# Node tiles of a graph layer: h and the aggregate mixed on VectorE, both normalisations on ScalarE, h made later

**Profile.** One profiled execution on the slowest core, in us unless ns is written; L12 is line 12 of the kernel. 1 busy time (PEld: TensorE's weight loads), 2 busy tenths in 40 slices (PEclk: granted clock), 3 DMA queues, 4 the chain that ended last, 5 costly groups with the idle time before them and its releaser, 6 DMA issues.

```text
span 1580.8 us, 34765 instructions
## 1 busy us (share of the span) xinstructions
PE 1404.2 (89%) x9535; PEld 1055.2 (67%) x9535; DVE 1186.1 (75%) x4400; ACT 982.7 (62%) x2443; POOL 1190.6 (75%) x1223
## 2 busy tenths in 40 slices
PE   3634999999999999999999999999999999999987
PEld 3523777766766766677767667766777767667766
DVE  5789778777777877787777777777777777777754
ACT  4936666666666666666666666666666666666632
POOL 7778777777777777777777777777777777777774
PEclk8965999999999999999999999999999999999995
DMA  8821122222222222222222222222222222222221
GB/s 219 225 80 39 49 60 66 60 63 63 59 63 63 63 63 60 60 63 61 61 64 63 60 63 63 63 63 60 63 63 61 63 63 61 61 63 63 63 66 42
DMA packets 98756, 109.43 MB, mean 69 GB/s; under 512 B 25158, under 2 KB 79162, under 8 KB 98570
## 3 DMA queue, kind: packets, MB, share of 16 engines
q0 software_dynamic: 38816, 79.57, 19.4%
q1 hardware_dynamic: 59754, 27.67, 6.3%
HBM read 94.33 MB, written 12.82 MB: 68 GB/s over the span
## 4 chain that ended last, share of the span: by engine, by line
POOL 67%; issue 22%; DVE 6%; PE 3%; ACT 1%; DMA 1%; DVEq 0%; SPq 0%; POOLq 0%; ACTq 0%
POOL gh L510 67%; PE ps L581 1%; DVE blocks L1142 1%; DVE mem L1181 1%; DVE mem L1177 1%; DVE st L1113 0%; PE ps L572 0%; DVE ones_hot L1194 0%; DMA gh<-in_src_dram 0%; PE ps L555 0%; DVE hot_sum L1207 0%; DMA gh<-messages,idx 0%; DVE gh L1201 0%; ACT mem L831 0%; ACT blocks L781 0%
## 5 line engine op out<-in xcount | busy, mean ns | idle before, releaser
L510 POOL DMA_INDIRECT gh<-messages,idx x1149 | 1126.1, 980 | 351.8 <-issue 349.3
L853 ACT CAST blocks<-ps 128x396 f32 (+1 forms) x1344 | 679.3, 507 | 426.5 <-PE ps L676 369.3
L687 PE MATMUL ps<-mem,blocks 128*128 128x385 bf16 x3136 | 693.5, 327 | 0.0
L665 PEld LDWEIGHTS ps<-gh 128*128 128x128 f32 x2426 | 410.8, 195 | 195.1 <-DMA gh<-messages,idx 150.2
L665 PE MATMUL ps<-gh 128*128 128x64 f32 x2426 | 450.4, 269 | 60.6 <-DMA gh<-messages,idx 53.4
L676 PE MATMUL ps<-ones_hot 128*128 128x396 bf16 (+1 forms) x1344 | 422.5, 333 | 38.5 <-ACT blocks L853 23.6
L1194 DVE TENSOR_SCALAR ones_hot<-iota_r,key 128x396 bf16<-128x396 f16 (+1 forms) x1344 | 414.9, 334 | 1.5 <-PE ps L676 1.3
L687 PEld LDWEIGHTS ps<-mem,blocks 128*128 128x128 bf16 x3136 | 305.8, 98 | 148.1
L1215 DVE TENSOR_TENSOR nodes<-nodes,ps 128x128 f32 x203 | 58.3, 287 | 198.3 <-PE ps L665 187.8
L676 PEld LDWEIGHTS ps<-ones_hot 128*128 128x128 bf16 x1344 | 161.0, 120 | 63.1 <-DVE ones_hot L1194 43.3
L1207 DVE TENSOR_REDUCE hot_sum<-gh 128x64 f32<-128x384 f32 x203 | 161.8, 797 | 0.2
(11 more groups left out here) (199 smaller groups left out, 1569.9 us busy)
## 6 DMA issues: line engine op xcount, KB each, us to landing
gh<-messages,idx POOLq DMA_INDIRECT x1149, 2.5
nodes<-in_x_dram SPq DMA_DIRECT2D x95, 64.0 KB
out_dram<-nodes SPq DMA_DIRECT2D x95, 64.0 KB
mem<-in_x_dram SPq DMA_DIRECT2D x13, 448.0 KB
messages<-mem SPq DMA_DIRECT2D x12, 448.0 KB, 4.0
messages<-blocks SPq DMA_DIRECT2D x2, 448.0 KB, 3.1
mem<-in_x_dram,idx POOLq DMA_INDIRECT x54
gh<-in_src_dram SPq DMA_DIRECT2D x1, 768.0 KB
```

Source lines behind the costliest of these rows:

```text
L510: return nc.gpsimd.indirect_dma_start(out=gat[:, s % 4, k * D:(k + 1) * D], out_offset=None, in_=table, in_offset=bass.IndirectOffsetOnAxi ...
L665: last = nc.tensor.matmul(psS[s % 2], gat[:, s % 4, k * D:(k + 1) * D], hot[:, s % 4, k, :], start=k == 0, stop=k == n - 1)
L687: last = nc.tensor.matmul(psD, A[:, hi, 0:DCOL], parts[:, hi, 0:3 * D + 1], start=hi == 0, stop=hi == NT - 1)
L853: nc.scalar.copy(A[:, hi0:hi1, ds(at, DWIN)], psA[b % 2][:, 0:n].rearrange("p (i c) -> p i c", c=DWIN)).then_inc(taken, 1)
```

**Starting point.**

| | before |
|---|---|
| median of 3 runs | 1585.29 us |
| profiled execution: its time / its span | 1582.63 / 1580.8 us |
| PE busy | 1404.2 us (89%) |
| VectorE (DVE) busy | 1186.1 us (75%) |
| ScalarE (ACT) busy | 982.7 us (62%) |
| GpSimd (POOL) busy | 1190.6 us (75%) |
| chain that ended last | POOL 67%, "issue" 22%, DVE 6%, PE 3% |
| POOL waits from 300 to 1450 us | 275.8 us of "issue" in 905 gathers, at most 0.3 each; nothing else |
| PE waits for gathers, same stretch | 121.5 us (weight loads), 41.1 us (matmuls) |
| granted clock of TensorE, 300 to 1520 / 1540 to 1560 us | 1.00 / 0.50 |

**Computes.**

```python
h = jnp.maximum(_layernorm(x, axis=-1), 0.0)          # x: 12500 x 128, float32
msg = jax.nn.relu(h[src] @ W1a.T) @ W1b.T              # 212,500 edges, sorted by dst
sums = jax.ops.segment_sum(msg, dst, num_segments=n)
cnt = jax.ops.segment_sum(ones, dst, num_segments=n)
agg = layer_norm(sums / jnp.maximum(cnt, 1.0), ln1_g, ln1_b)
fx = layer_norm(h + (h - agg) * w, ln2_g, ln2_b)
y = x + jax.nn.relu(jnp.concatenate([fx, agg], axis=1) @ W2a.T) @ W2b.T
```

**Change tried.** The transpose of h, its copy to SBUF and the matmul with `diag_h` go. `diag_h` is spread once, before the main loop, into a matrix with the weights `1 + w` in every row. VectorE multiplies h by it and adds the result of the `diag_a` matmul. In both layer norms VectorE now makes only the small shift, and ScalarE applies scale and shift to the 128x128 tile. h is made in a tile's fifth tick in place of two ticks ahead of its first. The pipeline has 18 ticks for 16.

```diff
             turn_edges(dst_f, dst_turned)
+            pe.wait_ge(diag_set, 2)
+            nc.tensor.matmul(ps[:, 7, P:2 * P], ones[:, :], diag_h[:, :], start=True, stop=True).then_inc(w_spread, 1)
...
-            def turn_node_h(t, q, earlier=None):
-                nc.tensor.transpose(pT[q], hn[q], ident[:, :]).then_inc(u_hT, 1)
...
             def mix(t, q):
                 pe.wait_ge(u_aT, t + 1)
-                nc.tensor.matmul(pY[q], hT[q], diag_h[:, :], start=True, stop=False)
-                nc.tensor.matmul(pY[q], aT[q], diag_a[:, :], start=False, stop=True).then_inc(u_y, 1)
+                nc.tensor.matmul(pY[q], aT[q], diag_a[:, :], start=True, stop=True).then_inc(u_y, 1)
...
-            def keep_node_h(t, q, n):
-                act.wait_ge(u_hT, t + 1)
-                nc.scalar.copy(hT[q], pT[q]).then_inc(u_hTs, 1)
...
+            def scale_sum(t, q, n):
+                act.wait_ge(u_shift, t + 1)
+                nc.scalar.activation(z1[q], pSum[q], ACT.Identity, scale=small[:, q, 4:5],
+                                     bias=small[:, q, 0:1]).then_inc(u_z1, 1)
+
+            def scale_mix(t, q, n):
+                act.wait_ge(u_shift2, t + 1)
+                nc.scalar.activation(z2[q], mixed[q], ACT.Identity, scale=small[:, q, 6:7],
+                                     bias=small[:, q, 1:2]).then_inc(u_z2, 1)
...
-                    for t, o in nodes_at(p + 2):
-                        if o == 0:
+                    for t, o in nodes_at(p):
+                        if o == 5:
                             node_h(t, lane[t], turn[t])
...
                 dve.wait_ge(u_scale, t + 1)
-                nc.vector.tensor_scalar(z1[q], pSum[q], mv2[:, q, 0:1], small[:, q, 4:5],
-                                        ALU.subtract, ALU.mult).then_inc(u_z1, 1)
+                nc.vector.scalar_tensor_tensor(out=small[:, q, 0:1], in0=mv2[:, q, 0:1], scalar=-1.0,
+                                               in1=small[:, q, 4:5], op0=ALU.mult, op1=ALU.mult).then_inc(u_shift, 1)
+
+            def weigh_h(t, q, n):
+                dve.wait_ge(u_h, t + 1)
+                nc.vector.tensor_tensor(hn[q], hn[q], diag_h[:, :], ALU.mult).then_inc(u_hw, 1)
 
             def mix_stats(t, q, n):
+                dve.wait_ge(u_hw, t + 1)
                 dve.wait_ge(u_y, t + 1)
-                nc.vector.bn_stats(st3[:, q, :], pY[q])
+                nc.vector.tensor_tensor(mixed[q], hn[q], pY[q], ALU.add).then_inc(u_mixed, 1)
+                dve.wait_ge(u_mixed, t + 1)
+                nc.vector.bn_stats(st3[:, q, :], mixed[q])
...
-                nc.vector.tensor_scalar(z2[q], pY[q], mv3[:, q, 0:1], small[:, q, 6:7],
-                                        ALU.subtract, ALU.mult).then_inc(u_z2, 1)
+                nc.vector.scalar_tensor_tensor(out=small[:, q, 1:2], in0=mv3[:, q, 0:1], scalar=-1.0,
+                                               in1=small[:, q, 6:7], op0=ALU.mult, op1=ALU.mult).then_inc(u_shift2, 1)
...
+                            if o == 6:
+                                weigh_h(*at)
```

More of the change, by code:

```diff
@@ L131, in gnn_kernel @@
     T_LAST = begins(NP)
-    free = [start[t] + 15 for t in range(done[NP - 1] - 2, done[NP - 1])]
+    free = [start[t] + 17 for t in range(done[NP - 1] - 2, done[NP - 1])]
     free = dict(zip((done[NP - 1] % 2, 1 - done[NP - 1] % 2), free)) | {2: T_LAST, 3: T_LAST}
@@ L141, in gnn_kernel @@
         start[t] = max(free[lane[t]], after[t], start[t - 1] + 2)
-        free[lane[t]] = start[t] + 15
-    TICKS_ALL = start[NT - 1] + 16
+        free[lane[t]] = start[t] + 17
+    TICKS_ALL = start[NT - 1] + 18
     before = [None] * NT
@@ L147, in gnn_kernel @@
         before[t] = max((i for i in range(t) if lane[i] == lane[t]), default=None)
-        assert before[t] is None or start[t] >= start[before[t]] + 15
+        assert before[t] is None or start[t] >= start[before[t]] + 17
         assert t == 0 or start[t] > start[t - 1]
     def nodes_at(p):
-        return [(t, p - start[t]) for t in range(NT) if 0 <= p - start[t] < 16]
+        return [(t, p - start[t]) for t in range(NT) if 0 <= p - start[t] < 18]
     def sums_after(t):
@@ L235, in lane_buffers @@
                 [part(blocks, (2 * i + q) * D, D) for q in range(2)]
-        xn, hn, hT, z1, aT, z2, fT, hid, res = (lane_buffers(i) for i in range(9))
+        xn, hn, mixed, z1, aT, z2, fT, hid, res = (lane_buffers(i) for i in range(9))
         src_raw = part(gh, 0, EB, P).bitcast(I32)
@@ L353, in gnn_kernel @@
             sem(n) for n in ("e_var", "e_std", "e_rstd", "e_norm", "e_hs", "e_turned", "e_copied", "e_made", "e_msg"))
-        u_h, u_hT, u_hTs = sem("u_h"), sem("u_hT"), sem("u_hTs")
+        u_h, u_hw, u_mixed, u_shift, u_shift2, w_spread = (
+            sem(n) for n in ("u_h", "u_hw", "u_mixed", "u_shift", "u_shift2", "w_spread"))
         u_sums = sem("u_sums")
@@ L452, in _ @@
                 for t in range(NT):
-                    if start[t] + 20 > start[late] and (t == 0 or start[t - 1] + 20 <= start[late]):
+                    if start[t] + 22 > start[late] and (t == 0 or start[t - 1] + 22 <= start[late]):
                         sp.wait_ge(applied, 3 * NP)
@@ L605, in _, with sums @@
             nc.tensor.matmul(ps[0:1, 7, 0:1], ones[:, 0:1], hit[:, 13:14], start=True, stop=True).then_inc(bad_summed, 1)
-            pe.wait_ge(diag_set, 2)
             pe.wait_ge(flag_set, 1)
-            def turn_node_h(t, q, earlier=None):
-                pe.wait_ge(u_h, t + 1)
+            def sums(t, q, totals, counts, earlier=None):
                 if earlier is not None:
                     pe.wait_ge(u_res, earlier + 1)
-                nc.tensor.transpose(pT[q], hn[q], ident[:, :]).then_inc(u_hT, 1)
-            def sums(t, q, totals, counts):
-                pe.wait_ge(u_hTs, t + 1)
                 nc.tensor.matmul(pSum[q], totals, W1bT, start=True, stop=True)
@@ L708, in _ @@
                         q = lane[t]
-                        if o == 0:
+                        if o == 1:
                             if q > 1:
                                 pe.wait_ge(taken, NBUILD)
-                            turn_node_h(t, q, before[t])
-                        if o == 1:
                             count, side, first = sums_after(t)
@@ L716, in _ @@
                             at = t * P - first
-                            sums(t, q, acc[:, side, at:at + P], cnt[:, side, at:at + P])
-                        if o == 4:
+                            sums(t, q, acc[:, side, at:at + P], cnt[:, side, at:at + P], before[t])
+                        if o == 5:
                             turn_agg(t, q)
-                        if o == 6:
+                        if o == 7:
                             mix(t, q)
-                        if o == 9:
+                        if o == 11:
                             turn_fx(t, q)
-                        if o == 11:
+                        if o == 13:
                             hidden(t, q)
-                        if o == 13:
+                        if o == 15:
                             project(t, q)
@@ L752, in one_node @@
                 def one_node(t, q, earlier):
-                    turn_node_h(t, q, earlier)
                     pe.wait_ge(u_sums, 2 * t + 2)
-                    sums(t, q, acc[:, q, 0:P], cnt[:, q, 0:P])
+                    sums(t, q, acc[:, q, 0:P], cnt[:, q, 0:P], earlier)
                     for f in (turn_agg, mix, turn_fx, hidden, project):
@@ L934, in _ @@
                         at = t, lane[t], turn[t]
-                        if o == 0:
-                            keep_node_h(*at)
                         if o == 2:
                             std_sum(*at)
-                        if o == 5:
+                        if o == 4:
+                            scale_sum(*at)
+                        if o == 6:
                             scale_agg(*at)
-                        if o == 7:
+                        if o == 8:
                             std_mix(*at)
                         if o == 10:
+                            scale_mix(*at)
+                        if o == 12:
                             scale_fx(*at)
-                        if o == 12:
+                        if o == 14:
                             relu_hidden(*at)
@@ L974, in one_node @@
                 def one_node(t, q, n):
-                    for f in (node_h, keep_node_h, take_sums, std_sum, scale_agg, std_mix, scale_fx, relu_hidden):
+                    for f in (take_sums, std_sum, scale_sum, node_h, scale_agg, std_mix, scale_mix, scale_fx, relu_hidden):
                         f(t, q, n)
@@ L1014, in find_keys @@
                 nc.vector.tensor_copy(key[:, :], flat[:, 0:EB * P]).then_inc(dst_set, 1)
+                dve.wait_ge(w_spread, 1)
+                nc.vector.tensor_copy(diag_h[:, :], ps[:, 7, P:2 * P]).then_inc(diag_set, 1)
                 dve.wait_ge(idx_set, 1)
@@ L1305, in _ @@
```

(11 more changed lines are left out.)

**Effect.** New time over old: 0.997, so close to no change.

The changed kernel took 1579.59 us (median of 6 runs, 1577.28 to 1580.82) beside 1584.13 us for the kernel before (6 runs, 1581.39 to 1585.79). The ratio is 0.997, 95% interval 0.9958 to 0.9983: faster by 0.3%, where slower was forecast. The profiled executions took 1582.63 us before and 1579.32 us after, with spans of 1580.8 and 1577.4 us.

What follows compares the result with a forecast made beforehand. The prediction took GpSimd's gathers to bound the kernel up to the last one at 1562 us. It summed 1585.3 + 4.2 (multiply) + 0.5 (tail) = 1590.0 us, range 1586.0 to 1594.0.

Steps and rivals of the forecast that it cites:

- what bounds the kernel: From about 160 us to the last gather at 1562 us, the chain of waits runs through GpSimd's gathers alone.
- TensorE's saving: A transpose and two-pass matmul per node tile go, 86 us in all; this shortens waits for gathers, not the end.
- the longer pipeline: In the stretch up to the last gather, the longer pipeline does not move the end.
- the multiply's 4.2 us: One new VectorE multiply of h per tile, 27 us in 97 tiles, delays gathers by 4.2 us (2.5 to 7.5).
- what reaches a gather: VectorE work with SBUF operands, large copies and fills delay gathers, 0.18 to 0.28 us per microsecond; PSUM reads cost nothing.
- The tail: After the last gather one tile's latency counts: diag_h matmul goes, add and longer normalisations come, net +0.5 us.

**Why the prediction was wrong.**

**The main cause of the gain.** GpSimd's gathers set the end of this kernel, so it becomes faster mainly where a gather becomes shorter. An undelayed gather takes 0.942 us; what it takes above that is called its excess here. Once in a period VectorE shifts the sums and fills a stretch of them with zeros. Before the change an fp16 compare stood right behind that fill, and 14 gathers that started beside such a pair took about 1.30 us for 0.94, 5.2 us of excess in all. The change lengthens the pipeline of a node tile by two ticks. That puts the add of the residual, which reads PSUM, between the fill and the compare, and 13 of the 14 slow gathers vanish. Two runs show it. With one drain of VectorE behind the fill and nothing else changed, the old kernel took 1578.5 us beside 1584.65, a ratio of 0.9968 (0.9956 to 0.9980). With the residual one tick later, the compare again behind the fill and all else of the change kept, the new kernel took 1583.4 us beside 1584.65, a ratio of 0.9999 (0.9985 to 1.0013). The change itself has 0.997 (0.9958 to 0.9983). Over the profiles of both kernels and six variants, all 33 gathers beside a fill with the compare directly behind it took 1.06 us or more, and all 74 beside a fill with something between took 0.94 or 0.95 us.

**Right: what bounds the kernel.** The chain of waits was said to be the gathers alone up to about 1562 us, with TensorE's saving off it. The chain after is the same, GpSimd 67% and issue 22%. The saving was put at 86 us; TensorE's busy time fell by 15.2 us (1404.2 to 1389.0), and nothing was gained through it.

**The step that failed: the longer pipeline, put at nothing.** It was said not to move the end, as work off the chain, and stood in the sum with nothing. The prediction did not ask which VectorE instruction would come to stand beside which. The two ticks took away 4.6 us of excess beside fills (5.2 to 0.6). The sum also held all other excess fixed. That was 26.9 us in all before and 21.7 after: the excess beside the fp16 compare changed by -2.8 us, beside the shift's copy by -1.2, beside the one-hot compare by +3.5. These three change with the phase of VectorE against the gathers in every variant, and one profile each does not tell a lasting effect from chance; a kernel's runs differ by 3 to 9 us among themselves. Which instruction stands behind the fill is fixed by program order.

**The term that was mis-sized: the multiply's 4.2 us.** The new multiply of h, both operands in SBUF, was said to delay gathers by 4.2 us (2.5 to 7.5). It was sized by the excess of all gathers per microsecond of such instructions, 0.18 to 0.28. By that rate 27 us of it give 4.9 to 7.6 us, so 4.2 does not even follow from it. And the excess depends on where an instruction stands, not on how long all of them run. A multiply of 0.29 us delays a gather only where it began first and still runs 0.125 us into it. In the profile 33 gathers started during one of the 98 multiplies; their excess is at most 0.09 us each, 0.67 us in all. With the multiply cut to one column the kernel took 1580.7 us beside 1584.17, a ratio of 0.9981 (0.9969 to 0.9993), where even 2.5 us less would have brought 0.9955.

**Half right: what reaches a gather.** VectorE instructions with both operands in SBUF, large copies and fills were said to lengthen gathers, and those that read PSUM not to. A fill by itself costs nothing (0.94 us). The fp16 compare, which reads one tile from SBUF, was left out, and it is beside 95 delayed gathers before, with 8.1 us. For the one-hot compare, an fp32 tensor-tensor with both inputs in SBUF, it holds: where it began first and still runs 0.125 us into a gather, the gather is late by what is left of it from that instant, to the median 0.00 us in 126 cases. By the Trainium skill's page "SBUF — State Buffer", section "Who interferes with whom", VectorE and GpSimd share one pair of SBUF ports, and in a conflict whichever issues first keeps it for the whole instruction while the other blocks. The trace agrees where the compare is first. Where the gather is first, an fp16 compare waits (0.55 us in the run with the drain, for a median of 0.32), but a one-hot compare does not: those that start 0.1 to 0.2 us into a gather take 0.55 us, as elsewhere.

**The tail: right in kind, too small.** +0.5 us was forecast for the part behind the last gather; it was +1.8 (17.6 to 19.4 us). With the 5.2 us that the last gather ends earlier (1563.2 to 1558.0), that is the 3.4 us by which the spans of the two profiles differ. The chain of waits of the changed kernel there (start, us, what):

```profile
1557.05 3.64 DMA gh<-messages,idx
...
1560.73 0.69 PE ps L661 x2
1561.42 0.53 PE ps L637 x2
1561.95 0.44 PE ps L624 x2
...
1562.48 0.30 DVE nodes L1290
...
1563.39 0.30 ACT small L880
...
1564.07 0.21 DVE st L1264
```

And of the kernel before:

```profile
1562.29 3.56 DMA gh<-messages,idx
...
1565.89 0.45 PE ps L665 x2
...
1567.58 0.30 DVE st L1261
```

In the changed kernel the last matmul on a gather (line 661) is followed by other tiles' projection (637) and mix (624). Then VectorE does the whole second norm of the tile before the last (1290 to 1301), and only then the statistics of the last tile's sums (1264). From the landing of the last gather to the end of those statistics it is 3.60 us (1564.28 - 1560.68), for 2.03 (1567.88 - 1565.85) before: two ticks more put that norm behind the last gather. The half clock adds. The windows of the changed kernel in the tail (us, PE busy, PEclk, DMA share, GB/s):

```profile
1555.00:1560.00 5.00, 5.00 (x25) 0.50 0.35 79
1560.00:1565.00 5.00, 2.58 (x11) 0.50 0.06 17
1565.00:1570.00 5.00, 3.33 (x10) 0.50 0.01 2
```

and of the kernel before, where the full clock came back for a few microseconds:

```profile
1555.00:1560.00 5.00, 4.99 (x24) 0.50 0.22 56
1560.00:1565.00 5.00, 4.20 (x31) 0.96 0.33 79
1565.00:1570.00 5.00, 2.30 (x10) 0.73 0.08 21
```

From 1560 to 1565 us the granted clock is 0.50 (1.2 GHz) after the change and 0.96 before. In the 5 us ahead of that TensorE had been busy for nearly all of the time in both (4.99 and 5.00 us). Why the clock came back in one and not in the other stays open. Four variants of the changed kernel (the residual a tick later, the same with a drain, h made early, the multiply cut to one column) tell roughly what it is worth: in each the clock was back at 1.00 for 3.4 us behind the last gather, and the part behind it took 18.5 to 18.6 us. So some 0.8 to 0.9 of the 1.8 us go with the missing clock. The rest, about 1.0 us, is an upper estimate for the order and the longer chain of a tile, for before the change the full clock lasted 6.8 us.

**What to carry to other kernels.**

Where software gathers on GpSimd set the pace, look at VectorE's program order beside them before counting saved work: which instruction stands behind which can cost or give more than a node pipeline's whole arithmetic. A drain, or an instruction that reads PSUM, between a long fill and a fast compare is worth a try; here it was one line in the old kernel, for 0.3%. And price a contention by the instant at which it bites and by who begins first, with the rows of single gathers, not by an average over all of them.

**What the runs showed of the hardware.**

- A fill beside a gather costs nothing (0.94 us). A fill with an fp16 compare queued behind it costs 0.36 us where the gather starts 0.31 us into the fill, though the compare's record begins only when the gather is about 0.3 us old. The excess fits the compare's end: it ends 0.495 us into the gather, and 0.495 - 0.125 = 0.37. With a drain between the two the gather loses nothing. That the queued compare takes hold of a shared path while the fill still runs would explain it; the runs show the effect and its cure, not that path.
- By the Trainium skill's page "SBUF — State Buffer", section "Who interferes with whom", a VectorE instruction with at most one SBUF input and no 2-port mode does not contend with GpSimd. The drain's run agrees for the fill: 0.94 us at a start 0.31 us into it.
- An indirect gather is held up by a tensor-tensor instruction: one beside the one-hot compare took 1.29 us for 0.94. By the Trainium skill's page "SBUF — State Buffer", section "Who interferes with whom", descriptor generation is inferred not to be held up by a tensor-tensor, and a VectorE instruction with two SBUF inputs contends with a GpSimd instruction that reads SBUF. The gather reads its indices from a tile in SBUF, so the measured delay agrees with the second; that the reading of the indices is what waits is not shown.
